# Expert gates: repeated over partitions by DMA in place of TensorE products, with a new step order

### Which function is being tuned?

```python
def _L0_ffn_ref(x, sW1, sb1, sW2, sb2, sW3, sb3, eW1, eb1, eW2, eb2, eW3, eb3, gW, gb):
    E, TOPK = (4, 2)
    def _experts_mlp(x, eW1, eb1, eW2, eb2, eW3, eb3):
        h = jax.nn.relu(jnp.einsum('baf,efh->ebah', x, eW1) + eb1[:, None, None, :])
        h = jax.nn.relu(jnp.einsum('ebah,ehg->ebag', h, eW2) + eb2[:, None, None, :])
        o = jnp.einsum('ebag,ego->ebao', h, eW3) + eb3[:, None, None, :]
        return jnp.moveaxis(o, 0, -1)
    all_out = _experts_mlp(x, eW1, eb1, eW2, eb2, eW3, eb3)
    shared = _shared_mlp(x, sW1, sb1, sW2, sb2, sW3, sb3)
    gates = jax.nn.softmax(x @ gW + gb, axis=-1)
    topv, topi = jax.lax.top_k(gates, TOPK)
    topw = jax.nn.softmax(topv, axis=-1)
    sel = jnp.take_along_axis(all_out, topi[:, :, None, :], axis=-1)
    return shared + jnp.sum(sel * topw[:, :, None, :], axis=-1)
```

### What was edited?

The gates are put into rows 64 to 95 of the turned tile, copied out by ScalarE into `full`, and eight transfers from SBUF to SBUF a unit repeat each row over 64 partitions of the tiles `G`. VectorE reads the second layer's product from its PSUM bank, takes the maximum with the negative bias and multiplies with the gate in one operation. What that leaves out, bias times gate times third layer, is put into the table `third` of the third layer's bias, which is computed once, and whose high and low parts stand in one product of 64 rows in place of two products. Bank `G` is no longer in PSUM. The preparing operations (`weights`, `third`, `third_split`) are issued during the last body of the attention. `PLAN` and `EMPTIES` are new, with the ring still of five banks; VectorE empties `w1` and `s0`, where it emptied `w6`.

```diff
-EMPTIES = {"empty_w0": "scalar", "empty_w1": "scalar", "empty_w2": "scalar", "empty_w3": "scalar", "empty_w4":
-    "scalar", "empty_w5": "scalar", "empty_w6": "vector", "empty_w7": "scalar", "empty_t": "scalar", "empty_s0":
-    "scalar", "empty_s1": "scalar"}
+PLAN = [
+    ("empty_w5", 0), ("empty_w7", 0), ("scale2", 1), ("zg1", 0), ("zg0", 0), ("w4", 0), ("w0", 0), ("scale1", 2),
+    ("exp2", 0), ("turn_gates", 0), ("zg2", 0), ("w1", 0), ("empty_w3", 0), ("s", 0), ("z1", 0), ("z2", 0),
+    ("z0", 0), ("y0", 0), ("turn2", 1), ("empty_t", 0), ("empty_w2", 0), ("zg3", 0), ("empty_w4", 0), ("gT", 0),
+    ("split_gates", 0), ("split", 1), ("lg", 1), ("gates1", 1), ("square2", 1), ("z3", 0), ("var1", 3),
+    ("root2", 1), ("empty_w0", 0), ("y1", 0), ("logits", 1), ("y2", 0), ("square1", 3), ("w6", 1), ("empty_s1", 0),
+    ("xs", 1), ("turn1", 2), ("w5", 1), ("gates2", 1), ("w7", 1), ("y", 0), ("out", 2), ("y_turn", 0),
+    ("gates3", 1), ("exp1", 1), ("new", 2), ("w3", 1), ("centre2", 2), ("y_rows", 0), ("ct", 2), ("var2", 2),
+    ("empty_w6", 1), ("empty_w1", 1), ("t", 1), ("w2", 1), ("root1", 2), ("empty_s0", 1),
+]
+EMPTIES = {"empty_w5": "scalar", "empty_w7": "scalar", "empty_w3": "scalar", "empty_t": "scalar",
+    "empty_w2": "scalar", "empty_w4": "scalar", "empty_w0": "scalar", "empty_s1": "scalar", "empty_w6": "scalar",
+    "empty_w1": "vector", "empty_s0": "vector"}
...
-EARLY = [[("square1", 0)],
-         [("square1", 1), ("var1", 0), ("root1", 0)],
-         [("scale1", 0), ("var1", 1), ("root1", 1)],
+EARLY = [[("square1", 0), ("weights", 0)],
+         [("square1", 1), ("var1", 0), ("root1", 0), ("third", 0)],
+         [("scale1", 0), ("var1", 1), ("root1", 1), ("third_split", 0)],
...
-            elif name[0] == "g" and name[1:].isdigit():
-                n = int(name[1:])
-                wait(pe, gt_done, u + 1)
-                wait(pe, zg_done, 4 * u + n)
-                c = n * 128
-                mm(G[:, 0:QF], spread[:, c:c + 128].bitcast(F32R), gT[k][:, :].bitcast(F32R),
-                   start=True, stop=True).then_inc(g_psum, 1)
...
                 if part == 2:
-                    for half in (third_high, third_low):
-                        last = mm(Y[:, 0:QF], half[:, :].bitcast(F32R), gT[k][:, :].bitcast(F32R), start=False,
-                                  stop=half is third_low)
+                    pe.wait_ge(gt_zero, 2)
+                    last = mm(Y[:, 0:QF], third[:, :].bitcast(F32R), gT[k][:, :].bitcast(F32R), start=False, stop=True)
...
             elif name == "gT":
                 wait(act, gt_psum, u + 1)
                 wait(act, y_psum, u - 1)
-                nc.scalar.activation(gT[k][0:4 * E, :].bitcast(F32R), B[0:4 * E, 0:QF], ACT.Copy)\
-                    .then_inc(gt_done, 1)
-            elif name[0] == "r" and name[1:].isdigit():
-                n = int(name[1:])
-                wait_filled(act, f"z{n}", u)
-                wait(act, zg_done, 4 * u + n - 1)
-                b = bank_of(f"z{n}")
-                nc.scalar.activation(zr[n % 2][:, :], A[b][:, 0:QF], ACT.Relu,
-                                     bias=w("b_e2", a=n // 2, b=n // 2 + 1)).then_inc(a_emptied[b], 1)
+                wait(act, g_spread[k], DMAS * (u // 2))
+                nc.scalar.activation(full[k][64:96, :], B[64:96, 0:QF], ACT.Copy).then_inc(g_wanted, 1)
+                nc.scalar.activation(gT[k][0:64, :].bitcast(F32R), B[0:64, 0:QF], ACT.Copy).then_inc(gt_done, 1)
...
             elif name[:2] == "zg":
                 n = int(name[2:])
-                wait_emptied(dve, f"z{n}", u)
-                wait(dve, g_psum, 4 * u + n + 1)
+                b = bank_of(f"z{n}")
+                wait_filled(dve, f"z{n}", u)
+                wait(dve, g_spread[k], DMAS * (u // 2 + 1))
                 wait(dve, (pair0_psum, y_psum)[n // 2], u)
-                v.tensor_tensor(zg[n][:, :], zr[n % 2][:, :], G[:, 0:QF], ALU.mult).then_inc(zg_done, 1)
+                v.scalar_tensor_tensor(out=zg[n][:, :], in0=A[b][:, 0:QF], scalar=below[:, n // 2:n // 2 + 1],
+                                       in1=G[k][n][:, :], op0=ALU.max, op1=ALU.mult).then_inc(a_emptied[b], 1)
...
             @block.tensor
             def _(pe):
-                pe.wait_ge(set_up, 7)
                 steps(pe, "tensor")
...
             @block.sync
             def _(sp):
+                def spread(u):
+
+                    k = u % 2
+                    sp.wait_ge(g_wanted, u + 1)
+                    for n in range(4):
+                        wait_emptied(sp, f"z{n}", u - 2)
+                    for n in range(4):
+                        for e in two:
+                            r = 64 + n % 2 * E + n // 2 * 2 + e
+                            row = full[k][r:r + 1, :].rearrange("p (o f) -> p o f", o=1).broadcast_to([1, 64, QF])
+                            sp.dma_start(G[k][n][64 * e:64 * e + 64, :], row).then_inc(g_spread[k], 16)
+
+                spread(0)
                 for u in range(NQ):
+                    if u + 1 < NQ:
+                        spread(u + 1)
                     sp.wait_ge(y_done, u + 1)
```

More of the change, by code:

```diff
@@ L69 @@
     ("r_mc", D), ("r_ve", D), ("r_hopw", H), ("r_out", D), ("r_gb", E),
-    ("r_delta", WN), ("r_lower", E * E), ("r_higher", E * E), ("spread", 4 * 128), ("third_b", 128),
+    ("r_delta", WN), ("r_lower", E * E), ("r_higher", E * E), ("third_m", 256), ("third_b", 128),
 ])
@@ L1269 @@
          [("scale2", 0), ("turn2", 0)]]
+PREPARE = ("weights", "third", "third_split")
 def project_and_experts(nc, sb, bank, sem, w, s, hid, comb, out, used, comb_ready, retrieval):
@@ L1276, in project_and_experts @@
         two = range(2)
+        DMAS, SET_UP = 8 * 16, 9
         room = [[x, 0, 6 * width] for x, width in zip(used, (2 * QF, QF, QF))]
@@ L1290, in project_and_experts @@
         ex, top = take("ex", [HP, QT * E], st), take("top", [HP, QT], st)
+        w1_high, w1_low = (sb(n, [128, E * 128], st) for n in ("w1_high", "w1_low"))
+        third, third_sum = sb("third", [128, 2 * D], st), take("third_sum", [128, 2 * D], st)
+        of_b2, below = take("of_b2", [128, 256], st), take("below", [128, 2], st)
+        gsplit = take("gsplit", [HP, QT // 2 * 96], st)
+        parts = gsplit[:, :].rearrange("p (t q c g) -> p t q c g", q=3, c=4, g=2 * E)
+        gate_twice = parts[:, :, 2:3, 0, :].broadcast_to([HP, QT // 2, 2, 2 * E])
         B = bank("B", st)
@@ L1302, in project_and_experts @@
         ahead = [(name, u) for section in sections[:-first] for name, u in section if 0 <= u < NQ]
-        early = [[step for step in slot if step in ahead] for slot in EARLY]
+        early = [[step for step in slot if step in ahead or step[0] in PREPARE] for slot in EARLY]
         begun = {step for slot in early for step in slot}
@@ L1323, in project_and_experts @@
         (ct_psum, ct_done, out_psum, new_done, xs_psum, xs_done, lg_psum, lg_done, g_step, g_exp, gates_done,
-         gt_psum, gt_done, split_done, g_psum, zg_done, shared_psum, pair0_psum, y_psum, yt_done, yr_psum, y_done,
+         gt_psum, gt_done, split_done, g_wanted, third_psum, shared_psum, pair0_psum, y_psum, yt_done, yr_psum, y_done,
          set_up) = (sem("tl_" + n) for n in (
              "ct_psum", "ct_done", "out_psum", "new_done", "xs_psum", "xs_done", "lg_psum", "lg_done", "g_step",
-             "g_exp", "gates_done", "gt_psum", "gt_done", "split_done", "g_psum", "zg_done", "shared_psum",
+             "g_exp", "gates_done", "gt_psum", "gt_done", "split_done", "g_wanted", "third_psum", "shared_psum",
              "pair0_psum", "y_psum", "yt_done", "yr_psum", "y_done", "set_up"))
         out_stored = [sem(f"out_stored{k}") for k in two]
+        third_step, gt_zero = sem("third_step"), sem("gt_zero")
+        g_spread = [sem(f"g_spread{k}") for k in two]
         b_read = {"turn1": ct_done, "out": new_done, "turn2": xs_done, "logits": lg_done, "turn_gates": gt_done}
@@ L1348, in wait_b @@
             at = b_uses.index((name, u))
-            if at:
+            if at == 0:
+                pe.wait_ge(set_up, SET_UP)
+            else:
                 before, v = b_uses[at - 1]
@@ L1428, in gpsimd @@
                 wait(pool, gt_psum, u)
-                nc.gpsimd.tensor_tensor(parts[:, :, 1, :], features(gw[:, :], 2 * E), parts[:, :, 0, :], ALU.subtract)\
+                nc.gpsimd.tensor_tensor(parts[:, :, 0:2, 1, :], gate_twice, parts[:, :, 0:2, 0, :], ALU.subtract)\
                     .then_inc(gates_done, 1)
@@ L1473, in tensor @@
                 wait_b(pe, name, u)
-            if name == "turn1":
+            if name == "third":
+                pe.wait_ge(set_up, 4)
+                for p in two:
+                    for pair, layer in enumerate(("eW3a", "eW3b")):
+                        c = pair * 128 + p * 64
+                        x = mm(B[0:64, p * D:p * D + D], of_b2[:, c:c + 64], w(layer), start=pair == 0, stop=pair == 1)
+                x.then_inc(third_psum, 1)
```

(90 more changed lines are left out.)

### What did one profiled run look like?

One profiled execution on the slowest core, in us unless ns is written; L12 is line 12 of the kernel. 1 busy time (PEld: TensorE's weight loads), 2 busy tenths in 40 slices (PEclk: granted clock), 3 DMA queues, 4 the chain that ended last, 5 costly groups with the idle time before them and its releaser, 6 DMA issues. The chain is left out here.

```text
span 470.3 us, 7385 instructions
## 1 busy us (share of the span) xinstructions
PE 402.4 (86%) x2254; PEld 287.4 (61%) x2254; DVE 319.2 (68%) x671; ACT 259.2 (55%) x438; POOL 123.3 (26%) x136
## 2 busy tenths in 40 slices
PE   3950079999999449999999999959999999999993
PEld 1640056777767338988998898956455456456441
DVE  0379858494848776668668769766768768778631
ACT  4687617465668375324333433136696686786761
POOL 0000071636262443232333237210220220220100
PEclk9995569999999659999999999987999999999998
DMA  1240000000000000000000000000000010000010
GB/s 37 61 189 1 1 1 0 0 0 0 0 1 1 1 1 0 2 1 0 0 0 0 0 0 1 0 2 0 1 22 17 6 23 13 11 22 13 10 24 22
DMA packets 8514, 5.72 MB, mean 12 GB/s; under 512 B 8081, under 2 KB 8209, under 8 KB 8361
## 3 DMA queue, kind: packets, MB, share of 16 engines
q1 hardware_dynamic: 8488, 5.41, 3.8%
HBM read 3.37 MB, written 2.04 MB: 11 GB/s over the span
## 5 line engine op out<-in xcount | busy, mean ns | idle before, releaser
L1003 ACT ACTIVATE sm<-at_f 125x250 f32<-125x250 f32 x32 | 12.1, 379 | 65.8 <-PE at_d L1078 65.7
L953 POOL TENSOR_TENSOR turned<-ua,vb 128x250 f32<-128x250 f32 x32 | 22.9, 715 | 84.4 <-DVE vb L1167 84.4
L1415 ACT ACTIVATE h<-A,main 128x500 f32<-128x500 f32 x56 | 35.0, 677 | 6.3 <-PE A L1455 6.3
L1384 POOL TENSOR_TENSOR cen<-cen,main 125x8 f32<-125x8 f32 x16 | 26.4, 1667 | 43.6 <-DVE cen L1369 43.6
L775 POOL TENSOR_TENSOR rstd<-var,main 125x8 f32<-125x8 f32 x8 | 13.0, 1642 | 85.7 <-DVE var L695 85.7
L1182 DVE TENSOR_TENSOR sm<-at_d,main 125x500 f32<-125x500 f32 x32 | 21.6, 676 | 16.2 <-PE at_d L1078 16.1
L527 PE MATMUL in<-main,xn 125*128 125x125 f32 x32 | 5.8, 311 | 30.1 <-DVE xn L704 30.1
L1166 DVE TENSOR_TENSOR ua<-cs,at_ab 128x500 f32<-128x500 f32 x32 | 21.5, 671 | 14.3 <-PE at_ab L1052 14.1
L1672 DVE TENSOR_TENSOR zg<-zr,G 128x500 f32<-128x500 f32 x32 | 21.5, 673 | 13.8 <-ACT zr L1568 11.6
L1463 PE MATMUL A<-h,main 128*64 128x500 f32 x128 | 30.0, 589 | 0.0
L1454 PE MATMUL A<-xsplit,w_high 128*128 128x500 f32 x64 | 27.4, 429 | 0.0
(11 more groups left out here) (293 smaller groups left out, 1171.9 us busy)
## 6 DMA issues: line engine op xcount, KB each, us to landing
main<-main_pack SPq DMA_DIRECT2D x1, 2565.5 KB, 9.2
tower_out<-y SPq DMA_DIRECT2D x8, 125.0 KB
tower_out<-y SPq DMA_DIRECT2D x8, 124.0 KB
win<-windows SPq DMA_DIRECT2D x4, 148.4 KB
tok<-tok_pack SPq DMA_DIRECT2D x1, 129.0 KB, 2.2
```

What stands on the lines that cost most here:

```text
L953: g(x[:, 0, :], y[:, 0, :], z[:, 0, :], ALU.subtract)
L1384: nc.gpsimd.tensor_tensor(N.rstd[u % 2][:, :], N.var[u % 2][:, :], w("minus_half", HP), ALU.pow)\
L1415: x = nc.scalar.activation(dst[:, :], src, ACT.Relu, bias=bias)
```

### What were the times without the change?

| what | value |
|---|---|
| median of three runs | 476.47 us (471.67 to 477.0) |
| profiled execution, its own time | 472.37 us |
| span in its profile | 470.3 us |
| TensorE matmul, busy | 402.4 us (86%) |
| VectorE, busy | 319.2 us (68%) |
| ScalarE, busy | 259.2 us (55%) |
| GpSimd, busy | 123.3 us (26%) |
| mean granted TensorE clock | 0.927 of full speed |

### What was expected?

TensorE was taken to bound the last stage: 15.8 us saved over eight sections plus 1 to 2 us at its start, about 17 us, less 1 us for VectorE, took 16 us from 476.5, giving 460.5 us (range 451 to 471).

### Faster or slower?

The kernel now needs 49.0% more time.

The changed kernel took 704.49 us (median of ten runs, 700.93 to 709.96), the kernel before 471.92 us (ten runs): a ratio of 1.490, with a 95% interval of 1.484 to 1.495. It is slower by about 233 us, where faster by 16 us was forecast. (The forecast started from 476.47 us, the median of three runs of the kernel before, which differ by 5 us among themselves.) The profiled execution took 704.86 us, with a span of 702.7 us.

The account below looks back on a forecast made before the run.

Parts of the forecast that it names:

- TensorE is the limit, and what leaves it leaves the time: Last stage: the chain of waits runs on TensorE alone, busy 17.83 of a section's 17.92 us, so removed work saves time.
- 1.97 us a section: Each last-stage section: four gate products (1.74 us) leave TensorE and one bias product goes (0.23 us saved); 15.8 us over eight.
- 1 to 2 us at the start of the stage: Start of the last stage, where TensorE stands nearly half of 10 us: moving VectorE's preparing work ahead saves 1 to 2 us.
- VectorE at about 14.6 us: VectorE empties about one more bank (0.7 us), about 14.6 us in a section of 16: near a second limit, 1 us deducted.
- The gates need about 5.6 us: Each section's repeated gates, 1.02 MB: 3.4 us at this kernel's packet time plus a 2.2 us landing, about 5.6 us.
- The new order has to leave that room: Condition in each section: about 5.6 us must fit between the turned gates and the first gated product, hiding the transfers.
- The slower case: Gates land late: some 4 us of each section's transfer exposed, section grows by 2 us, kernel takes about 492 us.
- The chance of 0.08: Whole kernel: the forecast's chance that the change ends slower by over 2%.

### Why was the prediction wrong?

**The main cause.** Repeating one SBUF row over 64 partitions by DMA costs 31.6 us a unit (four batches; the stage has eight units, one to a section), and TensorE stands for 26.9 us in each section. With no transfers from the third unit on, sections fall from 47.7 to 16.7 us; with the same transfers reading 64 rows instead of one, a unit's gates land in 6.8 us instead of 31.6 and the kernel takes 509.6 us in place of 704.5; with those used one unit later it takes 465.5 us.

**How the 47.7 us of a section come about.** TensorE is busy for 20.9 us and stands for 26.9. The work itself is 16.5 us at full clock, as the kernel without transfers shows. The other 4.3 us are the slower clock: in one section the profile grants 0.50 of full speed (1.2 of 2.4 GHz) from 524 us, soon after TensorE fell idle, until 558 us, though TensorE works again from 549 us on, and the four third-layer products that follow take 1.94 us there, 0.99 at full clock.

**"TensorE is the limit, and what leaves it leaves the time".** Right for the kernel before and for the change without its transfers: 17.9 us a section became 16.7, with TensorE busy in 16.5.

**"1.97 us a section".** The forecast's saving in TensorE products. They did go, but the section fell by 1.2 us (17.92 before, 16.72 with no transfers). In the chain of waits without transfers the four second-layer steps take 4.10 us, scattered, where before 3.51 us in two runs (2.67 for three of them back to back), and the gate-logit products 1.01 us in place of 0.77. The new order gives back some 0.8 us of what the products saved; the forecast counted the steps that leave and took the others as unchanged.

**"1 to 2 us at the start of the stage".** The saving expected from preparing earlier was not seen. The first gate-logit products start at 317.9 us in the changed kernel and at 317.0 us in the one that uses transfers from 64 rows a unit later, 316.6 us before. The last turning of a tile ahead of them starts 1.3 to 2.2 us later (310.9 and 311.8 us against 309.6), so that the 0.9 us by which the stretch between the two got shorter are lost again.

**"VectorE at about 14.6 us".** 14.5 us a section measured without transfers; it was no second limit, and the 1 us taken off for it was not needed.

**"The gates need about 5.6 us".** This is the step that failed: a unit's gates needed 31.6 us. The forecast priced the bytes at the mean that the whole kernel's packets had taken, 3.4 us for 1.02 MB, and added the landing of a 129 KB load, 2.2 us. Those packets belong to loads and stores whose rows lie in many partitions, and for a source of that form the price was not far off: read from 64 rows, the same bytes landed in 6.8 us, of which eight issues, which the forecast did not count, take 4.95. Here all pieces of a transfer read one row, and neighbouring transfers read rows that share its rate: 27 GB/s in stretches, 32 in the mean. Halving the bytes at the same number of pieces brought a unit to 14.8 us, so bytes set the price; moving the gate rows four partitions apart, one row a transfer as before, brought it to 21.0 us and the kernel to 622 us, so neighbouring rows share the limit. Whether reading one row 64 times costs anything beyond that was not run: rows four apart, at 21.0 us, stay far above the 6.8. The Trainium skill, "SBUF — State Buffer", section "Door 1: The DMA port swizzle", puts partitions 64 to 67 on one DMA port of 27.2 GB/s; the steady 27 in the trace agrees. By that figure, as an estimate, 1.024 MB through one port at a time would take 37.6 us; 31.6 was measured, which fits transfers from two ports that overlap in part.

**"The new order has to leave that room".** The order left 4.5 us between the copied gates and the first gated product, less than the forecast's own 5.6 us; the forecast named the condition and did not work it out. A unit's gates come behind the gated products of the unit before in VectorE's order, so a late transfer delays the next one too, and nothing is caught up later. The transfers from 64 rows, at 6.8 us, still made sections of about 21.4 us and a kernel slower by 7 to 8%. Used one unit later, but read from one row each, they made a kernel that took 597.2 us, at 30 us a section: notice alone would not have saved it either.

**The slower case**, gates that land late, was named with the right mechanism, at 4 us of a section's transfer exposed and 492 us for the kernel. TensorE stood for about 27 us. The chance of 0.08 stood on the price of 5.6 us.

### What carries over to other kernels?

Price a transfer by the partitions that its source reaches, not by its bytes at a mean rate; here a row repeated over 64 partitions moved at 27 GB/s in its slow stretches, and 64 different rows landed 4.6 times as fast in all (6.8 us against 31.6). Where a transfer stands between two engines, measure the room between the producer's end and the consumer's start, and set it against a transfer of the same form. When steps are taken off a busy engine with a new order, check that the steps that stay keep their price.

### What did the runs show of the hardware that was not expected?

An issue on SyncE's queue takes 0.47 to 0.6 us when the transfers ahead of it move on (64-row sources). With one-row sources only the first two issues of a unit take that, and later ones 1.9 to 4.7 us: slow transfers hold back the queue that issues. Eight transfers of 128 KB within SBUF, each from 64 rows to 64 rows, took 6.8 us together, 151 GB/s, issues and landing included; the eight issues filled 4.95 us of it.
